# Four chained graph layers on one core: the list scheduler's priorities by kind and layer, with short holds

## Chip, cores and metric

One Trainium2 chip, one core. The metric is the device time of one execution in microseconds (us), the median of the runs. Lower is better. TensorE is called PE, VectorE DVE, ScalarE ACT, GpSimd POOL and SyncE SP in the profile.

## What is computed

Sixteen graphs of 512 nodes with 256 features pass through four layers. All is float32.

```python
# L0, gated message passing (4 edge labels)
mask = (adj[None] == labels[:, None, None, None]); weight = mask / (sum(mask, -1) + 1e-8)
agg = einsum('dbmn,bnh->bmdh', weight, hid)
out = relu(agg @ Wd.T + bd)
r = sigmoid(out @ Wri.T + hid @ Wrh.T + b); z = sigmoid(out @ Wzi.T + hid @ Wzh.T + b)
n = tanh(out @ Wni.T + bni + r * (hid @ Wnh.T + bnh))
x = layernorm((1 - z) * n + z * hid)
# L1, twice (1a, 1b): masked attention (one head, width 128), x = layernorm(x + (attn @ x) @ Wc.T)
# L2: masked attention (one head, width 256), x = layernorm(x + (attn @ (x @ Wv)) @ Wo + bo)
# L3: masked attention with 8 heads of width 32, x = layernorm(x + heads @ Wo + bo)
```

## The kernel before, in words

Each float32 product is made of three matmuls on a high and a low part (`terms3`). The low part of each operand is made by ACT (a copy that rounds) followed by DVE (a subtraction). All 16 graphs run on the one core, two at a time: graph b uses slot b % 2 of every buffer, and its loads wait for the heads of graph b - 2.

The work of a graph is a list of steps (`parts_of`, line 85). A step is a kind, with its layer, graph and number, on one engine: for instance `("S", ("3", b, h), it)` is a 128 x 512 tile of scores of head h. The kinds in order of the chain:

- front: `lab`, `adj` (loads of adjacency on POOL's queue), `label` (edge mask), `cnt` and `high` (counts; is there any label above 1), `rc` (four reciprocals), `x`, `xT` (splits), `agg` (neighbour sums), `more`, `wd` (message), `hn`, `r`, `in`, `z` (gates), `lt` (transposition), `ln0`, `norm0`
- each of the layers 1a, 1b and 2: `xt` (transposition of x, with `affine` on POOL beside it), `q`, `k`, `v`, four tiles of `S` (scores, softmax) and `T` (transposition of the probabilities and split), `pv` (two blocks), `ln`, `norm`
- layer 3: `xt`, `q`, `k`, `v`, `stack` (copies by SP's queue), 32 tiles of `S` and `T`, with `ov`, `ht`, `hx` per head or pair of heads, then `y` (two blocks), `ln`, `norm`, `affine`, `store`.

PSUM has eight banks: two for score tiles (`psS`), two for turned tiles (`psT`), four shared by all other groups in the order of use (`psG`, `GBANKS = 4`). A bank is taken again by every fourth group, once the group four places back has been read (`claim`, line 1290, and in the planner `reader`, line 254). The score tiles go through a ring of four SBUF buffers (`RING = 4`).

The order on each engine is made when the program is built, by a list scheduler (`schedule`, line 273). Each engine and graph has up to three lanes (S, T and main), whose steps keep their order. At each turn the scheduler takes, among the first steps of all lanes whose needs are planned, the one that can start first in its own clock. Among equals it takes the one with the greatest sum of `way` (the longest chain of work behind the step) and `urgency` (an offset by engine and kind, line 392). Durations and signal lags are a table in the source (`MM`, `LAG`, the numbers in `parts_of`; a full-width matmul is 0.232 us). A stretch in which DVE and POOL would share a port is kept clear for some kinds (`POOL_PORT`, `DVE_PORT`). Where the plan leaves PE idle for over 0.6 us (`GAP`), `FILL` records a number of matmuls, 0.65 of the gap (`SHARE`) at 0.232 us, and `keep_busy` (line 1361) issues them ahead of the next step on a bank that is free; nobody reads their results. The engines then run their lists in order, with semaphore waits between them.

Of the kernel before, what the change touches and what calls it, by code (L numbers as in the profile page):

```python
# [24 lines left out]
ACT = mybir.ActivationFunctionType  # L25
# [11 lines left out]
GBANKS, RING = 4, 4  # L37
# [24 lines left out]
for _name in BIAS:  # L62
    if _name == "r":
# [15 lines left out]
LAG = {("PE", "ACT"): 0.2, ("PE", "DVE"): 0.2, ("PE", "Pool"): 0.25, ("ACT", "PE"): 0.24, ("ACT", "DVE"): 0.14, ("ACT", "Pool"): 0.2,  # L79
       ("DVE", "PE"): 0.23, ("DVE", "ACT"): 0.12, ("DVE", "Pool"): 0.35, ("Pool", "DVE"): 0.1, ("Pool", "PE"): 0.2, ("SP", "PE"): 0.2}  # L80
# [163 lines left out]
def delay(producer, consumer, lag):  # L244

    (pe, p), (ce, c) = producer, consumer
    if (p[0], c[0]) == ("norm", "norm") and (pe, ce) == ("DVE", "ACT"):
        return -0.79 if p[1] == "0" else -0.53
    if (p[0], c[0]) == ("norm", "xt"):
        return -0.55  # L250
    return lag + (0.0 if pe == ce else LAG.get((pe, ce), 0.2))


def reader(step):

    kind = step[0]
    if kind == "more":
        return []
    if kind == "lt":
        return [("ACT" if step[2] else "DVE", ("norm", "0", step[1]))]  # L260
    return [("ACT" if kind in ("cnt", "wd", "hn", "r", "z", "ov") else "DVE", step)]


def opens(step):

    if step[0] == "more" or step[0] in ("wd", "lt") and step[2] == 0:
        return step[1]
    if step[:2] == ("q", "3") and step[3] == 1:
        return step[2]
    return None  # L270


def schedule(fill):

    engines = ("PE", "ACT", "DVE", "Pool", "SP")  # L280
    parts, todo, after = {}, {}, {}
    for b in range(CHAIN):
        for part in parts_of(b):
            kind = part[1][0]
            lane = todo.setdefault((part[0], b, kind if kind in ("S", "T") else "main"), [])
            if lane:
                after.setdefault(lane[-1][:2], []).append((part[:2], 0.0))
            lane.append(part)
            parts[part[:2]] = part
    for part in parts.values():  # L290
        for need in part[4]:
            after.setdefault(need, []).append((part[:2], delay(need, part[:2], parts[need][3])))
    rest = {}

    def way(p):

# [12 lines left out]
    at = dict.fromkeys(todo, 0)  # L309
    groups, scores, turned, taken, meeting, port = [], [], [], 0, None, []  # L310
    for _ in range(len(parts)):
        best = None
        for k, lane in todo.items():
            if at[k] == len(lane):
                continue
            e, b, _ = k
            _, step, us, lag, needs = lane[at[k]]
            needs = list(needs)
            if step[0] == "labels" and groups:
                needs += reader(groups[-GBANKS])  # L320
            if e == "PE":
                if meeting is not None and step != ("wd", meeting, 1):
                    continue
                if step[0] not in ("S", "T") and groups and opens(groups[-1]) not in (None, b):
                    continue

                if step[0] == "S":
                    needs += [("DVE", p) for p in scores[-2:-1]]
                elif step[0] == "T":
                    needs += [("DVE", p) for p in turned[-2:-1]]  # L330
                elif len(groups) >= GBANKS:
                    needs += reader(groups[-GBANKS])
            if e == "DVE" and step[0] == "S":

                if taken == len(scores) or scores[taken] != step:
                    continue
                if taken >= RING:
                    needs.append(("PE", ("T",) + scores[taken - RING][1:]))
            if any(p not in end for p in needs):
                continue  # L340
            start = max([free[e]] + [end[p] + delay(p, (e, step), parts[p][3]) for p in needs])
            if e == "DVE" and step[0] in DVE_PORT:
                start = max([start] + [to for a, to in port[-8:] if a <= start < to])
            key = (start, -way((e, step)) - urgency(e, step))
            if best is None or key < best[0]:
                best = (key, k, step, us, lag)
        (start, _), k, step, us, lag = best
        e = k[0]
        if e == "PE" and start - free[e] > GAP:

            free_from = []
            for kind, users, deep in (("S", scores, 2), ("T", turned, 2), ("G", groups, GBANKS)):
                if len(users) < deep:
                    continue
                last = reader(users[-deep]) if kind == "G" else [("DVE", users[-deep])]
                if all(p in end for p in last):
                    free_from.append((max(end[p] + delay(p, (e, step), 0.0) for p in last), kind, len(users)))
            since, kind, n = min(free_from, default=(start, None, 0))
            count = int((start - max(since, free[e])) * SHARE / MM)
            if count and since < start:  # L360
                fill[step] = (kind, n, count)
        free[e] = start + us
        end[e, step] = start + us
        if e == "Pool" and step[0] in POOL_PORT:
            port.append((start, start + us))
        at[k] += 1
        order[e].append(step)
        if e == "PE":
            (scores if step[0] == "S" else turned if step[0] == "T" else groups).append(step)
        taken += e == "DVE" and step[0] == "S"  # L370
        if step[0] == "labels":
            meeting = step[1]
        elif step[0] == "wd" and e == "PE" and step[2] == 1:
            meeting = None
    return order, groups

FRONT_FIRST = {
    "PE": {"T": 80, "hn": 40, "in": 20, "r": -20, "v": -20, "xt": 40},  # L380
    "ACT": {"S": -20, "v": -10},
    "DVE": {"T": 80, "high": 10, "more": 20, "norm": -10, "q": 80, "rc": -40, "x": -20, "xt": 10},
    "Pool": {"lab": 80},
}
HEADS_FIRST = {
    "PE": {"S": 10, "T": 80, "ht": 80, "ov": 40},
    "ACT": {"S": -20, "ht": -20, "k": 40},
    "DVE": {"ht": 10, "y": -10},
}


def urgency(e, step):
    kind = step[0]
    heads = kind in ("ov", "ht", "hx", "y") or (step[1][0] if kind in ("S", "T") else step[1]) == "3"
    return (HEADS_FIRST if heads else FRONT_FIRST).get(e, {}).get(kind, 0)


FILL = {}
ORDER, GROUPS = schedule(FILL)
SPLIT = ("agg", "wd", "xt", "q", "k", "v", "hx")  # L400
NUMBER = {k: n for n, k in enumerate(GROUPS)}
# [1174 lines left out]
```

## Time and profile before

| | us |
|---|---|
| median of 3 runs | 2579.68 (2578.35 to 2585.3) |
| profiled execution, whole | 2584.09 |
| profiled execution, span | 2582.3 |
| mean granted TensorE clock | 0.981 |
| PE busy, of it filler matmuls (line 1373) | 2391.9, of it 187.6 |
| DVE, ACT, POOL busy | 2003.8, 1537.3, 493.4 |

Busy time of matmuls is counted with overlaps left out. A group's row gives its count and busy time, and behind the bar the engine's idle time just before it with the engine that ended it. Windows are stretches of the span with the busy time of each engine in them.

### The profile page before, as it was taken

Reading aid. Unit: us, or ns where it says so; the run is one execution under the profiler, and the core shown is the slowest. Engines: PE = TensorE matmul, PEld = TensorE weight load, DVE = VectorE, ACT = ScalarE, POOL = GpSimd, SP = SyncE. Lnnn points to the kernel's source line nnn. Section 1 sums busy time; section 2 is a strip of 40 time slices with the busy share of each in tenths; the row PEclk is TensorE's granted clock in tenths of the full one; section 3 lists DMA queues with packets and bytes.
Section 4 is the critical chain, followed back from the end, with each engine's and each line's share of the span. In section 5 each row is a group of like instructions: output and inputs, shape, how many; then the busy total and the mean of one; then the engine's idle time right before and its main releaser. Section 6 shows DMA issues by size and latency. Waiting matters only on the chain.

```text
span 2582.3 us, 43589 instructions
## 1 busy us (share of the span) xinstructions
PE 2391.9 (93%) x14936; PEld 2053.0 (80%) x14936; DVE 2003.8 (78%) x5333; ACT 1537.3 (60%) x3347; POOL 493.4 (19%) x255
## 2 busy tenths in 40 slices
PE   4999999999989999999999999999999999999997
PEld 3788787887878877798777887788877888778875
DVE  5588887788877888778876788767887678877777
ACT  3446773467635775448754487445874467834676
POOL 2121012311122111320122210212012220123101
PEclk7999999999999999999999999999999999999999
DMA  5001320013200132002320023100231013200111
GB/s 180 1 1 31 76 66 10 1 38 77 60 9 1 44 77 54 9 1 51 76 47 9 10 49 81 44 1 17 54 78 34 1 26 72 60 25 1 32 45 41
DMA packets 76101, 102.67 MB, mean 40 GB/s; under 512 B 13792, under 2 KB 46560, under 8 KB 75488
## 3 DMA queue, kind: packets, MB, share of 16 engines
q1 hardware_dynamic: 58976, 82.91, 11.6%
q0 software_dynamic: 16896, 16.78, 4.2%
q8 instruction: 135, 2.21, 0.3%
q14 instruction: 94, 0.77, 0.1%
HBM read 57.69 MB, written 8.39 MB: 26 GB/s over the span
## 4 chain that ended last, share of the span: by engine, by line
PE 60%; DVE 25%; issue 5%; ACT 5%; DMA 1%; SPq 1%; POOL 0%; DVEq 0%; POOLq 0%; ACTq 0%
PE group_bank L1322 41%; PE transposed_bank L1328 8%; PE scores_bank L1322 7%; DVE probs L1238 4%; DVE probsT_low L1245 3%; DVE ln_stats L1059 2%; DVE one_over_count L1145 2%; DVE x_nodes L1065 2%; PE group_bank L1433 2%; DVE xT_low L1224 1%; PE group_bank L1403 1%; DVE q_low L1226 1%; ACT probs L1013 1%; PE group_bank L1328 1%; SPq L908 1%
## 5 line engine op out<-in xcount | busy, mean ns | idle before, releaser
L1013 ACT ACTIVATE probs<-probs,negated_row_max 128x512 f32<-128x512 f32 x704 | 509.4, 725 | 215.3 <-DVE negated_row_max L1238 211.3
L1245 DVE TENSOR_TENSOR probsT_low<-transposed_bank,probsT_high 128x512 fp32r<-128x512 f32 x704 | 469.6, 684 | 77.6 <-ACT probsT_high L1021 74.0
L1238 DVE CUSTOM_DVE_ANT_0 probs<-scores_bank,mask_bias 128x512 f32<-128x512 f32 x704 | 469.0, 683 | 68.8 <-PE scores_bank L1322 34.3
L1328 PE MATMUL transposed_bank<-identity,probs 128*128 128x128 f32 x2816 | 405.3, 275 | 30.3 <-DVE probsT_low L1245 20.7
L1021 ACT CAST probsT_high<-transposed_bank 128x512 fp32r<-128x512 f32 x704 | 395.7, 587 | 57.3 <-PE transposed_bank L1328 49.2
L1328 PEld LDWEIGHTS transposed_bank<-identity,probs 128*128 128x128 f32 x2816 | 324.3, 141 | 94.4 <-ACT probs L1013 37.4
L951 POOL TENSOR_TENSOR x_nodes<-x_nodes,rows_replicated 128x1024 f32<-128x1024 f32 x80 | 191.8, 2398 | 853.4 <-PE group_bank L1433 747.4
L1322 PE MATMUL group_bank<-probsT_low,v 128*128 128x256 f32 x1024 | 276.7, 302 | 0.1
L1322 PE MATMUL group_bank<-probsT_high,v 128*128 128x256 f32 x1024 | 258.9, 285 | 0.0
L1322 PE MATMUL group_bank<-v_low,probsT_high 128*128 128x256 f32 x768 | 220.1, 287 | 9.2 <-DVE probsT_low L1245 9.2
L1322 PE MATMUL group_bank<-xT_low,weights_high 128*128 128x512 f32 x512 | 206.3, 403 | 16.6 <-DVE xT_low L1224 16.5
L1322 PE MATMUL scores_bank<-stack_k,stack_q 96*128 96x512 f32 x512 | 211.0, 450 | 10.9 <-DMA stack_k<-q_high 2.9
L1322 PE MATMUL group_bank<-v_high,probsT_high 128*128 128x256 f32 x768 | 217.1, 283 | 0.0
L1322 PE MATMUL group_bank<-v_high,probsT_low 128*128 128x256 f32 x768 | 217.1, 283 | 0.0
L1322 PE MATMUL group_bank<-xT_high,weights_low 128*128 128x512 f32 x512 | 201.0, 393 | 0.0
L1322 PE MATMUL group_bank<-xT_high,weights_high 128*128 128x512 f32 x512 | 200.8, 392 | 0.0
L1322 PEld LDWEIGHTS group_bank<-probsT_high,v 128*128 128x128 f32 x1024 | 198.2, 194 | 1.4
L1322 PEld LDWEIGHTS group_bank<-probsT_low,v 128*128 128x128 f32 x1024 | 196.8, 192 | 1.6 <-issue 0.5
L1007 ACT ACTIVATE q_high<-group_bank,bias_columns 128x512 fp32r<-128x512 f32 x160 | 108.9, 685 | 148.6 <-PE group_bank L1322 128.1
L953 POOL TENSOR_TENSOR x_nodes<-x_nodes,rows_replicated 128x1024 f32<-128x1024 f32 x80 | 192.0, 2401 | 6.3
L1226 DVE SCALAR_TENSOR_TENSOR q_low<-group_bank,bias_columns,q_high 128x512 fp32r<-128x512 f32 x160 | 118.9, 747 | 81.0 <-ACT q_high L1007 80.1
L1322 PEld LDWEIGHTS group_bank<-v_low,probsT_high 128*128 128x128 f32 x768 | 146.7, 191 | 16.7 <-issue 14.9
(179 smaller groups left out, 5383.7 us busy)
## 6 DMA issues: line engine op xcount, KB each, us to landing
x_unsplit<-in_x SPq DMA_DIRECT2D x16, 512.0 KB, 4.1
x_features<-in_xT SPq DMA_DIRECT2D x16, 512.0 KB, 5.2
labels_T<-in_adjT POOLq DMA_DIRECT2D x16, 512.0 KB, 5.8
mask_bias<-in_adj POOLq DMA_DIRECT2D x16, 512.0 KB, 5.8
stack_q<-q_high SPq DMA_DIRECT2D x128, 64.0 KB, 2.0
stack_k<-q_high SPq DMA_DIRECT2D x128, 64.0 KB, 2.0
stack_q<-xT_high SPq DMA_DIRECT2D x128, 64.0 KB, 2.0
stack_k<-xT_high SPq DMA_DIRECT2D x128, 64.0 KB, 2.0
```

The source lines that it names most:

```text
L951: nc.gpsimd.tensor_mul(xi[s][:], xi[s][:], g).then_inc(affine.sem, 1)
L953: nc.gpsimd.tensor_add(xi[s][:], xi[s][:], beta).then_inc(affine.sem, 1)
L1007: a = nc.scalar.activation(high, gbank(k), ACT.Identity, bias=col)
L1013: nc.scalar.activation(ring(k), ring(k), ACT.Exp, bias=nmax[:, shift_col(k)], scale=-1.0, accum_out=rsum[:, slot(u[1]), u[2], it:it + 1]). ...
L1021: nc.scalar.copy(pth[slot(u[1])][:, :, it * P:(it + 1) * P], turned(k).rearrange("p (j i) -> p j i", j=NT)).then_inc(pt_hi.sem, 1)
L1059: mark(nc.vector.bn_stats(stats[:, s, it, :], src))
L1065: a = nc.vector.scalar_tensor_tensor(out=xi[s][:, it, :], in0=gbank(k)[:, j * D:(j + 1) * D], scalar=scale[:, it:it + 1], in1=xi[s][:, it, :],
L1226: a = nc.vector.scalar_tensor_tensor(out=low, in0=src, scalar=col, in1=f32(high), op0=ALU.add, op1=ALU.subtract)
L1238: nc.vector.tensor_tensor_reduce(out=ring(k), in0=psS[:, n % 2, :], in1=mbias[slot(b)][:, it, :], scale=1.0, scalar=HIGHEST, op0=ALU.add, ...
L1245: nc.vector.tensor_sub(ptl[slot(u[1])][:, :, o], turned(k).rearrange("p (j i) -> p j i", j=NT), f32(pth[slot(u[1])][:, :, o])).then_inc(pt ...
L1322: mm = nc.tensor.matmul(ps, a, b, start=(n == 0), stop=(n == len(terms) - 1))
L1328: mm = nc.tensor.transpose(ps[:, n * P:(n + 1) * P], src, ident[:])
```

## The change

Three things change in the scheduler; steps, instructions, buffers and semaphores stay. First, `urgency` no longer has two sets of small offsets by kind (one for the heads, one for all else) but one offset for each engine and for each kind with its layer. Second, `hold` is new: a step with a hold competes as if it could start so much earlier. Third, waits for a bank, a ring slot or a score tile's reader are kept apart as `claims`, and are costed with the lag between the engines alone.

```diff
-            needs = list(needs)
+            needs, claims = list(needs), []
             if step[0] == "labels" and groups:
-                needs += reader(groups[-GBANKS])
+                claims += reader(groups[-GBANKS])
 ...
-            start = max([free[e]] + [end[p] + delay(p, (e, step), parts[p][3]) for p in needs])
+            start = max([free[e]] + [end[p] + delay(p, (e, step), parts[p][3]) for p in needs] +
+                        [end[p] + (0.0 if p[0] == e else LAG.get((p[0], e), 0.2)) for p in claims])
 ...
-            key = (start, -way((e, step)) - urgency(e, step))
+            key = (start - hold(e, step), -way((e, step)) - urgency(e, step))
             if best is None or key < best[0]:
-                best = (key, k, step, us, lag)
-        (start, _), k, step, us, lag = best
+                best = (key, k, step, us, lag, start)
+        _, k, step, us, lag, start = best
 ...
-FRONT_FIRST = {
-    "PE": {"T": 80, "hn": 40, "in": 20, "r": -20, "v": -20, "xt": 40},
-    "ACT": {"S": -20, "v": -10},
-    "DVE": {"T": 80, "high": 10, "more": 20, "norm": -10, "q": 80, "rc": -40, "x": -20, "xt": 10},
-    "Pool": {"lab": 80},
+FIRST = {
+    "Pool": {"adj": 500, "affine0": -1450, "affine1a": 870, "affine1b": 60, "affine2": -380, "affine3": 1190, "lab": 210,
+            "xT": -490, "z": 380},
+    "DVE": {"S1a": 890, "S1b": 380, "S2": -40, "S3": 170, "T1a": 690, "T1b": -200, "T2": 1160, "T3": 730, "agg": 300,
+            "bias": 1090, "high": -350, "ht": 700, "hx": 590, "in": -50, "k1a": 1700, "k1b": 960, "k3": 520,
+            "label": 580, "labels": 560, "ln0": 1300, "ln1a": 450, "ln1b": 2560, "ln2": -830, "ln3": -850,
+            "more": -1700, "norm0": 120, "norm1a": 920, "norm1b": 1000, "norm2": -350, "norm3": -360, "pv1a": -130,
+            "pv1b": -1230, "pv2": -100, "q1a": 340, "q1b": 430, "q2": 40, "q3": -1090, "rc": -1320, "v1a": -150,
+            "v1b": 40, "v2": 520, "v3": -1270, "wd": 20, "x": -1520, "xt0": 60, "xt1a": -870, "xt1b": 540, "xt2": 490,
+            "y": -700, "z": -1240},
+    "PE": {"S1a": -60, "S1b": -150, "S2": 60, "S3": 90, "T1a": 870, "T1b": -680, "T2": 230, "T3": 920, "agg": -450,
+            "cnt": 790, "high": 760, "hn": 360, "ht": 480, "hx": -330, "in": -10, "k1a": -60, "k1b": -680, "k3": -210,
+            "lt": 620, "more": 1510, "ov": 460, "pv1a": -2090, "pv1b": 70, "pv2": -510, "q1a": -620, "q1b": 890,
+            "q2": 490, "q3": 60, "r": -580, "v1a": 450, "v1b": -600, "v2": -20, "v3": 90, "wd": -140, "xt0": 380,
+            "xt1a": -690, "xt1b": -80, "xt2": -250, "y": -1160, "z": -500},
 ...
+HOLD = {
+    "Pool": {"adj": 0.2, "affine0": 0.8, "affine1b": 0.1, "affine2": 0.2, "z": 0.1},
 ...
+    "PE": {"S1a": 0.2, "S2": 0.2, "T1a": 0.1, "T1b": 0.2, "T2": 0.3, "agg": 0.3, "cnt": 0.1, "high": 0.8, "hn": 0.2,
+            "hx": 0.1, "k1b": 0.1, "lt": 0.1, "more": 0.1, "pv1a": 0.2, "pv1b": 0.2, "q1b": 0.2, "q2": 0.2, "xt0": 0.8,
+            "xt1a": 0.3, "xt1b": 0.2, "xt2": 0.3},
 ...
+LAYERED = ("xt", "q", "k", "v", "pv", "ln", "norm", "affine")
+
+def group_of(step):
+    kind = step[0]
+    if kind in ("S", "T"):
+        return kind + step[1][0]
+    return kind + step[1] if kind in LAYERED else kind
 
 def urgency(e, step):
-    kind = step[0]
-    heads = kind in ("ov", "ht", "hx", "y") or (step[1][0] if kind in ("S", "T") else step[1]) == "3"
-    return (HEADS_FIRST if heads else FRONT_FIRST).get(e, {}).get(kind, 0)
+    return FIRST.get(e, {}).get(group_of(step), 0)
+
+def hold(e, step):
+    return HOLD.get(e, {}).get(group_of(step), 0.0)
```

The tables for ACT and DVE's holds are left out here; they have values of the same sizes.

## Rows read from the trace of the kernel before

**Rows 1.** The page's busy times: engine, us (share of span), instructions.
```profile
PE 2391.9 (93%) x14936; PEld 2053.0 (80%) x14936; DVE 2003.8 (78%) x5333; ACT 1537.3 (60%) x3347; POOL 493.4 (19%) x255
```

**Rows 2.** Windows: from:to, us, busy PE, PEld, DVE, ACT, POOL (instructions), clock, DMA share, GB/s.
```profile
0.00:60.00 60.00, 27.74 (x118) 21.98 (x118) 29.50 (x66) 21.89 (x41) 12.96 (x21) 0.77 0.62 193
1057.00:1165.00 108.00, 104.69 (x685) 93.41 (x684) 77.40 (x245) 47.38 (x95) 26.55 (x12) 1.00 0.00 1
1165.00:1250.00 85.00, 81.41 (x542) 69.69 (x541) 69.93 (x178) 66.93 (x157) 11.14 (x6) 1.00 0.28 61
1250.00:1333.00 83.00, 79.00 (x482) 66.03 (x481) 69.07 (x164) 61.21 (x136) 12.39 (x8) 0.98 0.29 73
1333.00:1371.00 38.00, 31.63 (x159) 26.20 (x158) 30.88 (x77) 14.64 (x29) 10.96 (x5) 0.96 0.04 15
```

**Rows 3.** Groups of PE by line: the filler matmuls on the three kinds of bank.
```profile
L1373 PE MATMUL scores_bank<-weights_high 128*128 128x512 f32 x277 | 79.6, 422 | 0.1
...
L1373 PE MATMUL transposed_bank<-weights_high 128*128 128x512 f32 x206 | 63.0, 409 | 2.3
...
L1373 PE MATMUL group_bank<-weights_high 128*128 128x512 f32 x161 | 45.0, 406 | 0.0
```

**Rows 4.** Waits of PE: line waited <- releaser: us in total, times, longest.
```profile
PE transposed_bank L1328 <- DVE probsT_low L1245: 20.7, 74, 0.7
PE group_bank L1322 <- DVE take_more L1150: 20.6, 7, 3.0
PE group_bank L1322 <- DVE xT_low L1224: 16.5, 23, 4.0
...
PE group_bank L1403 <- DVE q_low L1161: 13.9, 7, 2.0
PE group_bank L1433 <- DVE x_nodes L1106: 13.1, 18, 2.3
```

**Rows 5.** PE in order of time around 1333 us: start, us, what [idle before].
```profile
1332.70 4.04 PE L1373 MATMUL scores_bank<-weights_high 128*128 128x512 f32 x17
1339.68 0.54 PE L1322 MATMUL group_bank<-weights_low,q_high 128*128 128x256 f32 x1 [2.94 <-DVE take_more L1150]
...
1342.37 2.38 PE L1373 MATMUL scores_bank<-weights_high 128*128 128x512 f32 x8
1345.80 1.09 PE L1433 MATMUL group_bank<-identity,x_nodes 128*128 128x128 f32 x8 [1.06 <-DVE x_nodes L1106]
```

**Rows 6.** DVE and POOL in order of time in the same stretch.
```profile
1337.98 0.94 DVE L1145 RECIPROCAL one_over_count<-one_over_count 128x128 f32<-128x128 f32 x1
1338.84 0.62 DVE L1149 TENSOR_REDUCE n_above<-group_bank 1x1 f32<-1x512 f32 x1
...
1341.28 0.16 DVE L1091 SCALAR_TENSOR_TENSOR ln_newton<-ln_std,ln_rstd 128x4 f32<-128x4 f32 x1
...
1349.51 2.36 DVE L1091 SCALAR_TENSOR_TENSOR ln_newton<-ln_std,ln_rstd 128x4 f32<-128x4 f32 x1
...
1349.46 2.39 POOL L953 TENSOR_TENSOR x_nodes<-x_nodes,rows_replicated 128x1024 f32<-128x1024 f32 x1
```

**Rows 7.** The start: chain, POOL's queue, landing of mask_bias, DVE and PE in time.
```profile
38.08 13.48 DMA labels_T<-in_adjT
...
38.81 1.50 POOL L931 DMA_DIRECT2D mask_bias<-in_adj  x2
...
DMA to landing us min/median/max: 15.3/16.2/17.1
...
51.58 1.23 DVE L1139 TENSOR_SCALAR label_mask<-labels_T 128x2048 fp32r<-128x2048 bf16 x1 [1.59 <-DMA labels_T<-in_adjT]
...
62.11 0.47 PE L1322 MATMUL group_bank<-label_mask,x_low 128*128 128x512 f32 x1 [3.04 <-DVE x_low L1132]
```

**Rows 8.** Window behind that wait, columns as in rows 2.
```profile
1339.80:1346.00 6.20, 5.14 (x22) 4.37 (x23) 4.90 (x20) 1.02 (x2) 0.00 (x0) 0.73 0.00 0
```

More of the change, by code:

```diff
@@ L327, in schedule @@
                 if step[0] == "S":
-                    needs += [("DVE", p) for p in scores[-2:-1]]
+                    claims += [("DVE", p) for p in scores[-2:-1]]
                 elif step[0] == "T":
-                    needs += [("DVE", p) for p in turned[-2:-1]]
+                    claims += [("DVE", p) for p in turned[-2:-1]]
                 elif len(groups) >= GBANKS:
-                    needs += reader(groups[-GBANKS])
+                    claims += reader(groups[-GBANKS])
             if e == "DVE" and step[0] == "S":
@@ L337, in schedule @@
                 if taken >= RING:
-                    needs.append(("PE", ("T",) + scores[taken - RING][1:]))
-            if any(p not in end for p in needs):
+                    claims.append(("PE", ("T",) + scores[taken - RING][1:]))
+            if any(p not in end for p in needs + claims):
                 continue
-            start = max([free[e]] + [end[p] + delay(p, (e, step), parts[p][3]) for p in needs])
+            start = max([free[e]] + [end[p] + delay(p, (e, step), parts[p][3]) for p in needs] +
+                        [end[p] + (0.0 if p[0] == e else LAG.get((p[0], e), 0.2)) for p in claims])
             if e == "DVE" and step[0] in DVE_PORT:
                 start = max([start] + [to for a, to in port[-8:] if a <= start < to])
-            key = (start, -way((e, step)) - urgency(e, step))
+            key = (start - hold(e, step), -way((e, step)) - urgency(e, step))
             if best is None or key < best[0]:
-                best = (key, k, step, us, lag)
-        (start, _), k, step, us, lag = best
+                best = (key, k, step, us, lag, start)
+        _, k, step, us, lag, start = best
         e = k[0]
@@ L375, in schedule @@
     return order, groups
-FRONT_FIRST = {
-    "PE": {"T": 80, "hn": 40, "in": 20, "r": -20, "v": -20, "xt": 40},
-    "ACT": {"S": -20, "v": -10},
-    "DVE": {"T": 80, "high": 10, "more": 20, "norm": -10, "q": 80, "rc": -40, "x": -20, "xt": 10},
-    "Pool": {"lab": 80},
-}
[L385 to L388, printed above, removed]
-}
+FIRST = {
[19 rows of a table added]
+}
+HOLD = {
[12 rows of a table added]
+}
+LAYERED = ("xt", "q", "k", "v", "pv", "ln", "norm", "affine")
[4 more added lines that the diff above has]
+    return kind + step[1] if kind in LAYERED else kind
 def urgency(e, step):
-    kind = step[0]
-    heads = kind in ("ov", "ht", "hx", "y") or (step[1][0] if kind in ("S", "T") else step[1]) == "3"
-    return (HEADS_FIRST if heads else FRONT_FIRST).get(e, {}).get(kind, 0)
+    return FIRST.get(e, {}).get(group_of(step), 0)
+def hold(e, step):
+    return HOLD.get(e, {}).get(group_of(step), 0.0)
 FILL = {}
```

13 rows, old and new, of tables (FIRST, HOLD) are left out of this document.

## Prediction

> **What bounds the kernel now.** I read the busy shares first. TensorE (PE) is busy 93% of the span, VectorE (DVE) 78% [rows 1]. That looks like a TensorE-bound kernel, but the share is inflated: line 1373 is `keep_busy`, which runs matmuls on weights whose results nobody reads. The PE groups by line show 277 + 206 + 161 = 644 of them [rows 3]. A run of 17 takes 4.04 us, and one alone 0.39, so they start (4.04 - 0.39) / 16 = 0.228 us apart [rows 5]: 644 x 0.228 = 147 us are filler. TensorE's own idle time is 2582.3 - 2391.9 = 190 us [rows 1], of which 60 - 27.7 = 32 us lie in the first 60 us, which are mostly weight preparation and first loads [rows 2]. So behind the first 60 us the useful matmuls leave open 158 + 147 = 305 us, 12% of the time. This is the most that an order can win, if it changes no duration. It is never all to be had, since each graph is a chain of stages and only two graphs are in work (two slots).
>
> The stages of one pair of graphs (one period of the steady state, 314 us) are in [rows 2]. From 1057 both graphs are in the dense layers (PE busy 104.7 of 108 us); then come two head stages, one graph after the other (81.4 of 85, 79.0 of 83), in which DVE is busy 69.9 and 69.1 us, the highest share anywhere; then a stretch from 1333 in which one graph leaves the heads and the other is in the gated front: 31.6 of 38 us, the lowest share, fillers included. So the kernel is bound by TensorE with DVE close behind in the heads, and by latency where neither graph has a large block ready.
>
> The list of TensorE's waits names the latency: DVE `take_more` 20.6 us, DVE `xT_low` 16.5, DVE `q_low` 13.9, DVE `x_nodes` 13.1, the turned tiles (`probsT_low`) 20.7 [rows 4]. The first four are 64 us of the 158. Followed at one place: two fills of 17 and of 8 matmuls surround the second `y` block, which starts at 1339.68 after another 2.94 us on `take_more` [rows 5]. The `y` block needs nothing of `take_more`. It needs the PSUM bank that `high` of the younger graph holds, and `high` is read on DVE at 1338.84, behind the `rc` reciprocals of 0.94 us each, in among the layer norms [rows 6].
>
> **What the plan sees.** The order is computed in the kernel's source by a list scheduler with its own table of durations. A filler is put down only where the plan has a gap above 0.6 us, and it takes 0.65 of the gap at 0.232 us each. So 644 fillers stand for at least 644 x 0.232 / 0.65 = 230 us of planned gaps, against 305 us open in the trace. The plan sees about three quarters of what is lost, and at the right places (the fillers stand where the residual waits are, [rows 5]). An order that shortens the plan therefore shortens the run, unless it wins in what the plan doesn't see.
>
> **The change, part by part.** No instruction of the computation is added or taken away, so the useful matmuls and the 2003.8 us of DVE stay. The count of fillers changes with the gaps; a filler that goes costs or saves nothing by itself.
>
> *The tables.* `way` is the length of the chain behind a step, and neighbouring graphs differ in it by about half of 314 us. The old offsets (at most 80) only break near ties, so the older graph goes first. The new ones reach -2090 and +2560, several periods, so for most pairs of ready steps the kind decides and not the graph. On TensorE the large blocks `pv1a` (-2090), `y` (-1160), `r` (-580), `z` (-500), `agg` (-450) go last and transposes `T1a`, `T3` first: long independent blocks are kept back and lie in the latencies of the other graph, which is what the stretch at 1333 lacks. On DVE the layer norm (`ln1b` 2560, `ln0` 1300) and the tile steps go ahead of `rc`, `x`, `more`, `z` (-1240 to -1700). In the example the norm and `y` would no longer queue behind the reciprocals; but `high` is in one lane behind the same graph's four `rc`, so its bank is held longer, and only `y`'s new last place on TensorE hides that. Bounds: nothing, or the whole 305 us. I split by the waits: 64/158 = 40% of the open time, 122 us, belongs to the front, norm and bank waits, which depend on whose step DVE takes first. I take half of that, 61 us. Of the other 183 us (turned tiles, scores, ends of chains, whose producer and consumer follow each other in any order) I take 8%, 15 us. Sum: 76 us less.
>
> *The holds.* A step with a hold may be chosen up to 0.1 to 0.8 us ahead of its readiness, and its engine then stands idle by plan. On TensorE, the holds times the steps of a graph come to 11.1 us, x16 = 178 us if each were used in full; the other bound is a gain, as a critical step is not caught behind a large block (24 half-width matmuls, 2.9 us by the plan's 0.119). A wait of 0.2 us (the commonest hold) against such a block is a good exchange; I count it inside the 76 us and put nothing on top.
>
> *Claims.* Waits for a bank or a ring slot now count the engine's own lag and no longer the producer's special lag (-0.55 us for norm to `xt`). It changes only the plan's clock. Bounds from the rows: nothing, or the 13.1 us of TensorE's `x_nodes` waits [rows 4] either way; nearer to nothing, as the same steps have a true need beside the claim. I take 0.
>
> *The start.* GpSimd (Pool) issues lab 0, lab 1, adj 0, adj 1 now. With `adj` held 0.2 and its graph's `lab` before it in its lane, the new order at the first tie is lab 0, adj 0, lab 1, adj 1. The second `labels_T` lands 13.5 us after its issue at 38.08, and DVE takes it at 51.58; the reciprocals of graph 0 and TensorE's first `x_low` matmul at 62.11 stand behind it [rows 7]. The first `mask_bias` lands 15.3 to 17.1 us after an issue at 38.8 [rows 7], at 54.1 by the shorter one. If lab 1 takes that place in the queue, it costs 54.1 - 51.6 = 2.5 us, once; bounds 0 (the 16 DMA engines share, and order matters little) and 56 - 51.6 = 4.4 us. I take 2.5.
>
> **The clock.** After the fills and waits of 1332 to 1340 the granted clock averages 0.73 over the next 6.2 us [rows 8], a mixture of its levels of 2.4 and 1.2 GHz. Over the whole span it averages 0.98, so at most 2%, 50 us, hangs on the clock in the present order. I change nothing in the sum for it. The Trainium skill ("TensorE: Matmul & The Clock Gate", section "HAM oscillation — how this bites in real kernels") says that gaps of TensorE let its clock be halved, and that this is paid at each gap. By that rule an order with shorter but more numerous gaps, and so fewer fillers (none is put below 0.6 us), might lose on the clock part of what it wins. The trace agrees in this place, where the low clock follows the longest wait of the period.
>
> **Sum.** The profiled execution took 2584.1 us (span 2582.3), 4.4 above the median of 2579.7. 2584.1 - 76 + 2.5 = 2510.6, and on the median's scale **2506 us**, 2.9% less.
>
> **The rivals.**
>
> *Deeper gain: the graphs change their phase.* The two head stages follow each other directly, 85 and 83 us [rows 2], and 146 us pass without heads. If the kinds' order spreads them half a period apart, each head stage (DVE-bound) has dense layers of the other graph beside it, and about half of the 305 us goes: 2584.1 - 152 + 2.5 - 4.4 = 2430. For it: DVE has 15.1 and 13.9 us free in the two head stages. Against: slot reuse ties the next graph's load to the end of its slot's heads.
>
> *No change: the gaps only move.* `high` keeps its place behind `rc`, the bank is claimed by another block, and each gap reappears before `xt` or `wd`. Then 2579.7 + 2.5 less a few us: 2578. For it: five different waits of like size [rows 4], so one removed uncovers the next.
>
> *Slower: the front starves in the heads.* With `rc`, `x`, `more` and `z` at -1240 to -1700 on DVE and tile steps at +170 to +1160, the younger graph's front (its four `rc` alone are 3.8 us of DVE) waits whenever a tile step is ready. DVE has just 13.9 us free of 83 there. If the front isn't done at the end of the heads, a second stretch like that at 1333 to 1346 opens per pair, with its fills and waits: from 1332.7 to 1339.7 and from 1342.4 to 1345.8, 10.4 us, x8 = 83 us. With half of the gain kept (38 us) that is 2580 + 83 - 38 + 2.5 = 2627. It decides from 76 / 8 = 9.5 us lost per pair. Against: priorities act only among steps that are ready at the same time, so the 13.9 us that DVE has free would still go to the front.
>
> *Not seen by the plan: GpSimd beside DVE.* A 4-element `ln_newton` took 2.36 us at 1349.51 while GpSimd's 2.39 us addition ran from 1349.46; the like takes 0.16 [rows 6]. The scheduler knows this for six kinds, not for `ln`. With the norms now first on DVE, they may meet GpSimd's `affine` more or less often. A Pool block is 4.8 us per layer; one more such 2.2 us stall per graph on the chain is 16 x 2.2 = 35 us, which gives 2541 and lies in my forecast's own range.
>
> **How the numbers follow.** Chances: forecast 0.60 (2506, its own range 2460 to 2560), deeper gain 0.13, no change 0.12, slower 0.15. The range that should hold 8 in 10 goes from 2438 to 2590: it leaves out half of the deeper gain and nearly all of the slower case. A change within 0.3% (8 us) can't be told from none in this kernel: same 0.09 (most of the third case); faster 0.76; slower 0.15.
>
> **What would show it.** If right: fewer than 644 fillers by some 150; TensorE's waits on `take_more`, `x_nodes` and `xT_low` shrink together; the stretch between the heads and the dense layers shows above 34 of 38 us; `labels_T` lands last at about 54 us and the first `x_low` matmul starts at 64 to 65 us; useful matmul time is unchanged. Deeper gain: the stages no longer come as two head stages in a row. No change: as many fillers, at other steps. Starvation: DVE is busier in the heads and idler behind them, and the waits on `label_mask` or `x_low` grow. The sum fails most easily in its fraction, half of the front waits and 8% of the rest, which no row fixes.

## The result, and the profile after

The changed kernel takes 2416.05 us (median, 2410.0 to 2417.09) against 2579.14 us: a ratio of 0.9358, interval 0.9337 to 0.9379, 6.4% faster or 163 us. The forecast was 2506 with a range from 2438: right in sign, but its gain of 74 us is less than half of the measured one, and 2416 lies outside the range.

The page of the changed kernel, its part 1 (as in [rows 1]):

```profile
PE 2287.7 (95%) x14578; PEld 1981.4 (82%) x14593; DVE 1979.2 (82%) x5333; ACT 1534.3 (64%) x3347; POOL 502.1 (21%) x255
```

Its filler matmuls, from the groups of PE by line (as in [rows 3]):

```profile
L1410 PE MATMUL group_bank<-weights_high 128*128 128x512 f32 x191 | 54.3, 410 | 2.6 <-DVE x_nodes L1143 2.6
...
L1410 PE MATMUL scores_bank<-weights_high 128*128 128x512 f32 x96 | 28.3, 403 | 0.0
...
L1410 PE MATMUL transposed_bank<-weights_high 128*128 128x512 f32 x14 | 4.4, 396 | 0.0
```

There are 191 + 96 + 14 = 301 fillers, busy for 87.0 us, against 644 and 187.6. The span fell from 2582.3 to 2415.3, by 167.0 us in the profiled executions, and TensorE's account gives all of it: its idle time went from 190.4 to 2415.3 - 2287.7 = 127.6 (62.8 us), filler busy time fell by 100.6, and the busy time of all other matmuls moved from 2204.3 to 2200.7 (3.6). 62.8 + 100.6 + 3.6 = 167.0. DVE, ACT and POOL have the same instruction counts.

TensorE's waits in the changed kernel (as in [rows 4]):

```profile
PE group_bank L1359 <- DVE label_mask L1176: 16.9, 2, 15.3
...
PE transposed_bank L1365 <- DVE probsT_low L1282: 9.2, 33, 0.6
PE group_bank L1359 <- DVE q_low L1263: 9.1, 8, 1.2
...
PE group_bank L1359 <- DVE take_more L1187: 5.0, 7, 0.9
...
PE group_bank L1470 <- DVE x_nodes L1143: 3.0, 12, 0.4
```

`take_more` went from 20.6 to 5.0 us, `x_nodes` from 13.1 to 3.0, `probsT_low` on the turned bank from 20.7 to 9.2, and TensorE's wait for `xT_low` is gone from the list. `label_mask` at the top is the wait for the first loads of graphs 0 and 1, at the start (15.3 and 1.5 us).

Where the time was won is seen best in the stages of one period. The windows below are cut at the first score tile of the heads of graph 6, the first one of graph 7, the last one of graph 7, and the first one of graph 8. The tiles are found by their place in the order of DVE's `probs` instructions. First the kernel before, columns as in [rows 2]:

```profile
1172.00:1247.00 75.00, 72.10 (x494) 62.92 (x495) 62.25 (x159) 60.00 (x142) 8.77 (x6) 1.00 0.27 56
1247.00:1311.00 64.00, 59.92 (x368) 49.17 (x367) 58.00 (x149) 53.17 (x124) 8.00 (x4) 0.97 0.30 74
1311.00:1485.00 174.00, 163.97 (x999) 142.73 (x997) 126.74 (x355) 76.95 (x150) 43.97 (x21) 0.99 0.07 17
```

Then the changed kernel:

```profile
1098.00:1171.00 73.00, 70.86 (x479) 61.59 (x478) 64.18 (x176) 59.69 (x141) 11.14 (x6) 1.00 0.23 52
1171.00:1249.00 78.00, 74.53 (x469) 63.45 (x468) 70.19 (x172) 60.72 (x139) 10.65 (x6) 1.00 0.29 68
1249.00:1388.00 139.00, 135.13 (x861) 118.42 (x863) 110.33 (x315) 69.02 (x137) 40.50 (x18) 1.00 0.08 21
```

A period of two graphs takes 290 us instead of 313. The stretch of the heads didn't shrink. It grew from 139 to 151 us, and the heads of graph 7 from 64 to 78, with DVE busier there (70.2 instead of 58.0 us). What shrank is the stretch without heads: 174 to 139 us. So the heads now carry work that used to follow them. In the order lists of the two sources it can be named: between the first head tile of graph 7 and the last `ht` of its heads, TensorE does 20 groups of graph 8 instead of 13 (a group is a step of the main lane, without tiles). The seven further ones are the last gates (`in`, `z`), `lt` twice, the two `xt` in front of layer 1a and the first `q` of layer 1a. Layer 1a of graph 8 starts 15 us behind the heads of graph 7 (1264 against 1249) and no longer 50 us (1361 against 1311). The two graphs kept their phase: the heads of graph 7 start 75 us behind those of graph 6 before and 73 us after.

The stretch of 38 us behind the last head tile holds 35.3 us of TensorE's work; the prediction had named "above 34 of 38 us" as a sign:

```profile
1249.00:1287.00 38.00, 35.30 (x222) 30.04 (x224) 36.47 (x99) 17.54 (x36) 8.84 (x4) 1.00 0.17 43
```

The start came out as forecast in kind. In the changed kernel, POOL's queue, DVE and the first `x_low` matmul (as in [rows 7]):

```profile
35.63 0.96 POOL L961 DMA_DIRECT2D labels_T<-in_adjT  x1 [29.55 <-POOLq L632]
36.59 0.76 POOL L968 DMA_DIRECT2D mask_bias<-in_adj  x1
37.33 0.76 POOL L961 DMA_DIRECT2D labels_T<-in_adjT  x1
...
53.09 2.49 POOL L973 TENSOR_TENSOR xT_low<-x_features,xT_high 128x1024 fp32r<-128x1024 f32 x1 [14.26 <-ACT xT_high L1004]
...
52.13 1.23 DVE L1176 TENSOR_SCALAR label_mask<-labels_T 128x2048 fp32r<-128x2048 bf16 x1 [3.52 <-DMA labels_T<-in_adjT]
53.27 2.85 DVE L1177 TENSOR_SCALAR label_above<-labels_T 128x2048 bf16<-128x2048 bf16 x1
...
65.60 0.47 PE L1359 MATMUL group_bank<-label_mask,x_low 128*128 128x512 f32 x1 [1.56 <-DVE x_low L1169]
```

The first `mask_bias` now goes ahead of the second `labels_T`, and the first `x_low` matmul starts at 65.60 instead of 62.11, though the load of graph 0 was issued 1.5 us earlier. In the kernel before, that load and the second `label_above` were:

```profile
37.11 1.72 POOL L924 DMA_DIRECT2D labels_T<-in_adjT  x2 [30.96 <-POOLq L595]
...
52.73 0.69 DVE L1140 TENSOR_SCALAR label_above<-labels_T 128x2048 bf16<-128x2048 bf16 x1
```

### The profile page after: what moved, and what is told of

Its sections match the earlier page's. It is cut to its first block, busy times and chain, and to the rows that moved or that the text cites. A ratio compares the mean times of both kernels' runs of the same rounds, so it can differ in the third digit from the quotient of the medians.

```text
span 2415.3 us, 42888 instructions
## 1 busy us (share of the span) xinstructions
PE 2287.7 (95%) x14578; PEld 1981.4 (82%) x14593; DVE 1979.2 (82%) x5333; ACT 1534.3 (64%) x3347; POOL 502.1 (21%) x255
## 3 DMA queue, kind: packets, MB, share of 16 engines
q8 instruction: 132, 2.16, 0.4%
## 4 chain that ended last, share of the span: by engine, by line
PE 73%; DVE 15%; ACT 5%; issue 4%; DMA 1%; POOL 0%; SPq 0%; POOLq 0%; ACTq 0%; DVEq 0%
PE group_bank L1359 48%; PE scores_bank L1359 10%; PE transposed_bank L1365 9%; DVE probsT_low L1282 3%; DVE probs L1275 3%; PE group_bank L1470 2%; ACT probsT_high L1058 1%; PE group_bank L1440 1%; DVE ln_stats L1096 1%; PE group_bank L1365 1%; DVE one_over_count L1182 1%; ACT probs L1050 1%; ACT x_nodes L1034 1%; DVE label_mask L1176 1%; DVE x_nodes L1102 1%
## 5 line engine op out<-in xcount | busy, mean ns | idle before, releaser
L1282 DVE TENSOR_TENSOR probsT_low<-transposed_bank,probsT_high 128x512 fp32r<-128x512 f32 x704 | 463.3, 683 | 84.6 <-ACT probsT_high L1058 82.0
L988 POOL TENSOR_TENSOR x_nodes<-x_nodes,rows_replicated 128x1024 f32<-128x1024 f32 x80 | 192.3, 2404 | 1386.2 <-PE group_bank L1470 1092.2
L1365 PE MATMUL transposed_bank<-identity,probs 128*128 128x128 f32 x2816 | 397.3, 276 | 15.3 <-DVE probsT_low L1282 9.2
L990 POOL TENSOR_TENSOR x_nodes<-x_nodes,rows_replicated 128x1024 f32<-128x1024 f32 x80 | 200.1, 2502 | 6.3
L1359 PE MATMUL scores_bank<-stack_k,stack_q 96*128 96x512 f32 x512 | 190.3, 431 | 10.1 <-DVE negated_row_max L1275 6.9
```

What stands on the lines that cost most here:

```text
L988: nc.gpsimd.tensor_mul(xi[s][:], xi[s][:], g).then_inc(affine.sem, 1)
L990: nc.gpsimd.tensor_add(xi[s][:], xi[s][:], beta).then_inc(affine.sem, 1)
L1282: nc.vector.tensor_sub(ptl[slot(u[1])][:, :, o], turned(k).rearrange("p (j i) -> p j i", j=NT), f32(pth[slot(u[1])][:, :, o])).then_inc(pt ...
L1359: mm = nc.tensor.matmul(ps, a, b, start=(n == 0), stop=(n == len(terms) - 1))
L1365: mm = nc.tensor.transpose(ps[:, n * P:(n + 1) * P], src, ident[:])
```

## The experiments

Three theories. A, overlap: the gain is the next graph's chain carried beside the heads. B, local order (the prediction's): the gain is norms and tiles ahead of the reciprocals on DVE. C, a fitted set: the parts of the change are worth little or less than nothing alone, and one number can lose everything. A and C don't exclude each other.

**The end of the front behind the heads** (everything else new):

```diff
-        add("PE", ("lt", b, ip), 0.47, ("DVE", ("z", b, 1)))
+        add("PE", ("lt", b, ip), 0.47, ("DVE", ("z", b, 1)), ("PE", ("ht", b - 1, 3)) if b >= SLOTS and b % 2 == 0 else None)
```

> The new kernel with one more need in the plan: in each even graph from graph 2 on, the transposition `lt` at the end of the front may come on TensorE only behind the last `ht` of the heads of the graph before. Everything that the new order has placed between (lt, xt0, the first q of layer 1a: five groups behind the gates) leaves the head stage; no wait is added on the chip beyond the order. Theory A (overlap): the new order wins because it carries the next graph's chain from the gates to the first q beside the head stage, so that layer 1a starts 15 us behind the heads and not 50. Then this kernel gives back about half of the 163 us, 2480 to 2510. Theory B (local order): the win is that layer norm and tiles go ahead of the reciprocals on VectorE and TensorE waits less for take_more, x_nodes and xT_low. Then this costs a latency of some us in a few places, below 30 us in all, 2420 to 2445.

Measured: 2504.67 us (2503.14 to 2506.12), ratio to before 0.970 (0.9678 to 0.9722). 89 us of the 163 are gone again. That is theory A's number (2480 to 2510), and not B's (2420 to 2445). Beside the heads of graph 7 lie 15 groups of graph 8 instead of 20. The stages, cut as above (graphs 6, 7, 8):

```profile
1134.00:1207.00 73.00, 70.86 (x480) 61.52 (x479) 64.22 (x176) 59.68 (x141) 11.13 (x6) 1.00 0.23 52
1207.00:1285.00 78.00, 75.13 (x452) 64.19 (x451) 68.29 (x161) 60.01 (x139) 10.64 (x6) 0.96 0.29 67
1285.00:1440.00 155.00, 147.28 (x913) 128.97 (x914) 116.87 (x331) 70.73 (x140) 39.62 (x18) 0.98 0.08 19
```

The heads are as in the changed kernel, 73 and 78 us; only the stretch behind them grew, from 139 to 155. And the wait that the prediction had put on DVE's order came back without any change of DVE's priorities:

```profile
PE group_bank L1470 <- DVE x_nodes L1143: 29.8, 15, 4.4
...
PE group_bank L1359 <- DVE take_more L1187: 5.5, 7, 0.9
```

In the period shown, TensorE in order of time behind the heads:

```profile
1294.53 4.93 PE L1410 MATMUL scores_bank<-weights_high 128*128 128x512 f32 x20
...
1303.55 1.97 PE L1470 MATMUL group_bank<-identity,x_nodes 128*128 128x128 f32 x8 [4.09 <-DVE x_nodes L1143]
```

While the norm of the front of graph 8 runs, TensorE has 20 fillers and a wait, 9.0 us in all, and no matmul that is used. `take_more` stays low. So the `x_nodes` wait depends on what runs beside the norm. But the norm itself is longer here too. On DVE, from its first step to its last:

```profile
1293.70 1.42 DVE L1096 BATCH_NORM_STATS2 ln_stats<-group_bank 128x6 f32<-128x256 f32 x4
...
1295.65 0.95 DVE L1182 RECIPROCAL one_over_count<-one_over_count 128x128 f32<-128x128 f32 x1
...
1302.51 0.99 DVE L1143 TENSOR_SCALAR x_nodes<-group_bank,ln_mean_var,ln_rstd 128x256 f32<-128x256 f32 x2
```

and in the changed kernel:

```profile
1246.16 1.41 DVE L1096 BATCH_NORM_STATS2 ln_stats<-group_bank 128x6 f32<-128x256 f32 x4
...
1251.54 0.99 DVE L1143 TENSOR_SCALAR x_nodes<-group_bank,ln_mean_var,ln_rstd 128x256 f32<-128x256 f32 x2
```

That is 8.8 us against 5.4, with all four `rc` of the other graph in among the norm's steps and none in the changed kernel; in the kernel before it is 13.1 us with three of them. So of the 13 us that a period loses here, up to 3.4 can be norm and reciprocals meeting on DVE, the prediction's local picture. DVE's offsets don't decide that alone: with the old offsets on DVE and the overlap kept (below) no `rc` falls into the norm either, and it takes 5.0 us.

**The whole front behind the heads**: the same need on `cnt`.

```diff
-    add("PE", ("cnt", b), 4 * MM, ("DVE", ("label", b)))
+    add("PE", ("cnt", b), 4 * MM, ("DVE", ("label", b)), ("PE", ("ht", b - 1, 3)) if b >= SLOTS and b % 2 == 0 else None)
```

> As the run with lt behind the heads, but with the first TensorE step of the front, cnt: the whole front of each even graph (20 groups of TensorE instead of the last seven) comes behind the heads of the graph before. That run cost 89 us for the last steps, 12.6 us for each of 7 places. Theory A (time follows how far the chain gets beside the heads): a further loss of 50 to 120 us, 2555 to 2625. If only the hand-over at the end of the heads mattered, 2500 to 2520.

Measured: 2559.1 us (2558.46 to 2560.51), ratio 0.9915 (0.9898 to 0.9932). The stages:

```profile
1177.00:1229.00 52.00, 50.51 (x349) 42.39 (x348) 49.19 (x133) 48.38 (x119) 6.36 (x4) 1.00 0.32 70
1229.00:1281.00 52.00, 48.70 (x340) 41.23 (x338) 49.78 (x135) 46.47 (x114) 5.52 (x3) 1.00 0.39 90
1281.00:1488.00 207.00, 197.96 (x1175) 168.98 (x1175) 145.84 (x395) 95.06 (x183) 49.23 (x23) 0.99 0.07 18
```

With no front of the even graph beside them the heads take just 52 us each, with DVE busy 49 of 52, and the rest takes 207. Three points lie in one order: 20, 15 and 0 groups of the next even graph beside the heads give 2416, 2505 and 2559 us, with 139, 155 and 207 us behind them. Of these three, the heads alone are the fastest where the whole is slowest. The third point isn't pure: in its plan the odd graph too has less of its own work beside the heads of the even one (9 groups instead of 16 between the first head tile of graph 6 and its last `ht`). And the order holds among these three alone: the kernel before has 13 groups there and takes 2579.

**Only the claims** (old offsets, no holds, claims at the engines' lag). `old_urgency` is the old function on the old tables; its lines are left out here and below.

```diff
+HOLD = {}
 ...
 def urgency(e, step):
+    if e in ('PE', 'ACT', 'DVE', 'Pool'):
+        return old_urgency(e, step)
     return FIRST.get(e, {}).get(group_of(step), 0)
```

> Only the third part of the change: bank and ring claims are costed with the engines' lag alone, the old tables of offsets and no holds. Theory A and B alike: within 10 us of before, 2570 to 2590, since a claim's cost only moves the plan's clock by tenths of a us. If it were the claims that won, it would lie near 2416.

Measured: 2568.42 us (2566.24 to 2570.34), ratio 0.9943 (0.9926 to 0.9961). A small gain of 0.6%, just below the 2570 to 2590 that was expected; the waits on `take_more` and `xT_low` stay at 20.5 and 17.0 us.

**The new kernel without holds**:

```diff
+HOLD = {}
```

> The new kernel without any hold. If the offsets carry the gain (as the prediction counted it, with nothing for the holds), about 2430. If offsets and holds are one fitted set, the chain of ties that leads to the overlap breaks and most of the gain goes: 2540 to 2600, with as many fillers as before (600 to 750).

Measured: 2641.2 us (2639.2 to 2644.59), ratio 1.0228 (1.0204 to 1.0251), with 737 fillers. Slower than before, and above the interval that theory C had named (2540 to 2600). The heads of graphs 5 to 8 start at 990, 1196, 1308 and 1512, neither in close pairs nor evenly.

**The new kernel with the old costing of claims**:

```diff
-                        [end[p] + (0.0 if p[0] == e else LAG.get((p[0], e), 0.2)) for p in claims])
+                        [end[p] + delay(p, (e, step), parts[p][3]) for p in claims])
```

> The new offsets and holds, but claims costed in the old way. If the claims' costing is worth nothing, as predicted, about 2416 to 2420. If the tables fit only the clock for which they were chosen, the order falls out of its pattern and the time is 2550 to 2620.

Measured: 2706.13 us (2705.13 to 2711.72), ratio 1.0487 (1.046 to 1.0514). This too is above the interval of the fitted set, 2550 to 2620. The part that is worth 0.6% with the old tables is worth 290 us with the new ones. The phase is other than in all kernels so far: the heads of graphs 5, 6, 7, 8 start at 999, 1164, 1329 and 1492, evenly. This is the arrangement that the prediction had as its deeper gain, and it is slower than the kernel before.

**One number on TensorE** (in its table; the rest of the line stays):

```diff
-    "T3": 920
+    "T3": 0
```

> The new kernel with one number changed: on TensorE the offset of the heads' transpositions T3 from 920 to 0. Theory A in its robust form (any table that prefers the heads' tiles gets the overlap): a small loss, below 30 us. Theory C (the set is fitted as a whole and one decisive number loses the pattern): slower than the kernel before, 2600 to 2780, with 650 to 800 fillers.

Measured: 2757.69 us (2755.0 to 2760.26), ratio 1.0677 (1.0655 to 1.0698), with 381 + 302 + 63 = 746 fillers. Even phase again (heads at 1026, 1190, 1357, 1522).

**One number on DVE** (again the rest of the line stays):

```diff
-    "rc": -1320
+    "rc": 0
```

> The new kernel with VectorE's offset of rc at 0 instead of -1320: the single number that the prediction's example turned on. Theory B: the waits on take_more and x_nodes come back (about 20 us each) and nothing else, 2450 to 2480. Theory C (a fitted set): the pattern breaks and the loss is out of proportion, 2600 to 2720.

Measured: 2710.58 us (2708.2 to 2711.22), ratio 1.0499 (1.048 to 1.0518). Even phase (997, 1166, 1332, 1495). Its stages, cut at the first and last head tile of graph 5 and of graph 6 in turn, and the head of TensorE's waits:

```profile
997.00:1074.00 77.00, 72.11 (x478) 59.87 (x477) 64.20 (x179) 58.15 (x138) 10.39 (x5) 1.00 0.19 41
1074.00:1166.00 92.00, 80.98 (x453) 67.56 (x453) 63.74 (x152) 37.20 (x72) 20.29 (x10) 0.94 0.13 30
```

```profile
PE scores_bank L1359 <- DVE q_low L1263: 47.4, 10, 6.6
PE group_bank L1359 <- DVE q_low L1263: 27.4, 20, 2.7
PE group_bank L1359 <- DVE xT_low L1261: 24.7, 30, 4.2
```

In the stretch of 92 us between two heads TensorE is busy 81.0, with a clock of 0.94. In this order list a graph has its work from the end of layer 1b to the projections of layer 3 there, beside the front of the next one, and TensorE waits for the split of `q` and of `xT`, 99.5 us in these three rows. The phase holds the three slowest kernels. That the phase itself costs the time, and not what else differs in these orders, isn't shown.

**The old offsets with the new holds** (and the new costing of claims):

```diff
 def urgency(e, step):
+    if e in ('PE', 'ACT', 'DVE', 'Pool'):
+        return old_urgency(e, step)
     return FIRST.get(e, {}).get(group_of(step), 0)
```

> The old offsets with the new holds and the new costing of claims. Without holds this kernel took 2568 us. If the holds have a value of their own, they win 10 to 20 us here (2548 to 2558); if they are of use only with the tables they were made for, 2565 to 2600.

Measured: 2609.11 us (2604.58 to 2612.6), ratio 1.0102 (1.0079 to 1.0124): the holds lose 41 us where they are put on the tables that they weren't made for (2568.4 without them), and win 225 us on those that they were (2641.2 without). It was expected at 2565 to 2600 if the holds are of use only with their own tables. The stages, cut as above:

```profile
1178.00:1266.00 88.00, 84.09 (x559) 72.22 (x559) 70.35 (x191) 62.97 (x146) 11.23 (x6) 0.98 0.24 51
1266.00:1342.00 76.00, 71.28 (x435) 59.08 (x435) 63.18 (x157) 57.52 (x130) 10.52 (x6) 1.00 0.25 62
1342.00:1502.00 160.00, 150.91 (x928) 129.97 (x927) 120.05 (x345) 73.95 (x146) 41.43 (x19) 0.99 0.07 18
```

This run sets a limit to theory A. It has 19 groups of graph 8 beside the heads of graph 7, nearly as many as the changed kernel, and the stretch behind them is short (160 us), but the heads take 164 us instead of 151, and TensorE waits 44.4 us for `x_nodes`. How far the chain gets beside the heads doesn't decide by itself: what it costs in the heads counts as well.

**The old offsets on DVE alone**:

```diff
 def urgency(e, step):
+    if e in ('DVE',):
+        return old_urgency(e, step)
     return FIRST.get(e, {}).get(group_of(step), 0)
```

> The new kernel with the old offsets on VectorE alone (its holds and all other engines stay new). The prediction put the gain on VectorE's order: norms ahead of the reciprocals. By that all but 15 us of the gain would go, 2560 to 2580. By theory A it depends on whether the front still gets beside the heads: TensorE's and ScalarE's offsets decide that too, and a good part of the gain stays, 2440 to 2500.

Measured: 2467.3 us (2466.2 to 2471.85), ratio 0.9563 (0.9544 to 0.9583). Theory A had named 2440 to 2500, the prediction's local order 2560 to 2580. All of DVE's new offsets together are worth 51 us in the new kernel; TensorE's waits on `x_nodes` and `take_more` come back in part:

```profile
PE group_bank L1491 <- DVE x_nodes L1164: 19.5, 22, 2.2
...
PE group_bank L1380 <- DVE take_more L1208: 11.6, 6, 1.9
```

The phase and the overlap stay (1a of graph 8 starts at 1293, 21 us behind the last head tile of graph 7). Beside the run with `rc` alone this is the sharpest sign of theory C: the whole table taken back costs 51 us, one number of it 295 us.

**The order of the first loads**:

```diff
 ORDER, GROUPS = schedule(FILL)
+_pool = ORDER["Pool"]
+_pool[0:4] = [("lab", 0), ("lab", 1), ("adj", 0), ("adj", 1)]
```

> The new kernel with the first four loads on GpSimd's queue in the order of the old one (lab 0, lab 1, adj 0, adj 1). In the new kernel the second labels_T landed 14.8 us after its issue (13.5 before), and the first x_low matmul started at 65.6 us against 62.1, though the loop's first load was issued 1.5 us earlier: 5.0 us later relative to it. Also label_above took 2.85 us, while GpSimd's xT_low ran from 53.09. If the order of the loads is the cause of all, the first x_low matmul comes 3 to 5 us earlier and the median is 3 to 5 us lower. If the transfers share the DMA engines whatever the order, below 1 us.

Measured: 2410.68 us (2408.89 to 2416.38), ratio 0.9339 (0.9321 to 0.9357). The median is 5.4 us below that of the changed kernel (3 to 5 were expected), and the intervals of the two ratios overlap, so the times alone don't tell the two kernels apart. The trace shows the place, DVE, POOL and PE in order of time:

```profile
48.88 1.23 DVE L1178 TENSOR_SCALAR label_mask<-labels_T 128x2048 fp32r<-128x2048 bf16 x1 [0.77 <-DMA labels_T<-in_adjT]
50.02 0.69 DVE L1179 TENSOR_SCALAR label_above<-labels_T 128x2048 bf16<-128x2048 bf16 x1
...
52.48 4.77 POOL L975 TENSOR_TENSOR xT_low<-x_features,xT_high 128x1024 fp32r<-128x1024 f32 x2 [13.32 <-ACT xT_high L1006]
...
60.18 0.47 PE L1361 MATMUL group_bank<-label_mask,x_low 128*128 128x512 f32 x1 [2.55 <-DVE x_low L1171]
```

`label_mask` starts 3.25 us earlier (48.88 for 52.13), and `label_above` takes 0.69 and not 2.85 us, and is over before POOL's `xT_low` starts. Together 5.4 us, as measured at the first `x_low` matmul (60.18 for 65.60). It is the lowest median of all runs.

**No fillers, new and old**:

```diff
 ORDER, GROUPS = schedule(FILL)
+FILL.clear()
```

> The new kernel without its 301 filler matmuls; they compute nothing that is read. If the fillers hold up TensorE's clock, it falls in more stretches: mean granted clock 0.95 to 0.97 and 20 to 50 us slower. If not, within 5 us.

> The kernel before without its 644 fillers. More and longer idle stretches than the new kernel, so the clock falls more often: mean 0.90 to 0.95 and 50 to 120 us slower, if fillers hold the clock; within 5 us if they don't. The difference to the same step on the new kernel tells how much of the 163 us the clock could explain.

Measured: the new kernel 2438.69 us (2435.06 to 2439.13), ratio 0.9438 (0.9419 to 0.9457), mean granted clock 0.970 for 0.987. The kernel before 2641.96 us (2640.43 to 2652.85), ratio 1.0243 (1.0216 to 1.0269), clock 0.940 for 0.981. The fillers save 22.6 us in the new kernel and 60 to 63 us in the old one; without them the change would be worth 203 us. TensorE's busy time for the matmuls that are used grows without the fillers, from 2200.7 to 2246.9 us in the new order and from 2204.3 to 2303.2 in the old one. The Trainium skill ("TensorE: Matmul & The Clock Gate", section "HAM oscillation — how this bites in real kernels") has idle gaps halve the clock, and the traces agree: with the same order and more idle time (190.4 for 127.6 us in the new one) the mean clock falls. The prediction's fear, that fewer fillers would cost clock, is answered by the clock of the changed kernel: it rose from 0.981 to 0.987 with half the fillers.

## Why the prediction was wrong, point by point

**What bounds the kernel** was read rightly in the main. 305 us were open behind the first 60 us (158 idle, 147 of fillers), and the gain came out of these. After, the same account gives 127.6 idle, less the 60 - 25.9 = 34 of the first 60 us:

```profile
0.00:60.00 60.00, 25.87 (x105) 19.94 (x106) 29.00 (x62) 22.08 (x41) 11.39 (x21) 0.72 0.62 193
```

That leaves 94, and 301 x 0.228 = 69 us of fillers: 163 us are open, 142 less. Two readings were off. By the head tiles the two head stages of the kernel before run from 1172 to 1311, not from 1165 to 1333, so 174 us and not 146 pass without heads. And DVE's 2003.8 us didn't stay: they fell to 1979.2.

**The step that failed is the term of the tables**: "I take half of that, 61 us", of the front waits, and 8% of the rest, 76 us together. It measured 142 us in the same units, 47% of the open time and not 25%. I priced each gap as a local wait that another choice on DVE would shorten, at half of its length. The first experiment shows that in the new order 89 of the 163 us hang on five groups of the next graph lying beside the heads: behind the heads the norm has nothing beside it and meets the reciprocals, and the whole stretch gets longer. And I kept the share of "ends of chains" at 8%, since neither producer nor consumer can be moved; but what lies beside them can, as the 9.0 us without a used matmul in that experiment show. The other 74 us are not taken apart by a run, and their cause stays open. The run that gives back the 89 still has them, with just two groups more of the next even graph beside the heads than the kernel before (15 and 13): its heads take 151 instead of 139 us, the stretch behind them 155 instead of 174. A part may be the norm, 8.8 us there and 13.1 in the kernel before: 4.3 us in each of 7 periods are 30 us, an estimate that takes all of it to lie on the chain.

**What the plan sees** was put at three quarters of the loss, and the step that would have put a number on it is missing. The scheduler is part of the source and can be run without the chip. In the source of the kernel before its plan ends at 2480 us, in that of the changed kernel at 2331: 149 us less. With 149 in place of the 76 the sum gives 2433. The plan's length ranks nearly all the orders of this study: 2331, 2390 (old offsets on DVE), 2411 (`lt` behind the heads), then 2467 (old offsets with holds), 2480 (before), 2485 (only claims) and 2486 (front behind), then 2508 (no holds), 2529 (old claims), 2534 (`rc`) and 2603 (`T3`). Only the four from 2467 to 2486 don't stand in the order of their times (2609, 2579, 2568 and 2559).

**DVE's order.** The example (norms and `y` ahead of `rc`) was right as to `take_more`: 20.6 to 5.0 us. But all DVE offsets together, taken back in the new kernel, cost 51 us, a third of the gain, and `take_more` stays low in the experiment that loses 89. The norm does come free of the reciprocals, as forecast (13.1 to 5.4 us), but it stays free with the old offsets on DVE.

**The holds at 0.** Wrong in both directions: the new kernel is 225 us slower without them, the old offsets are 41 us slower with them. **The claims at 0**: 13 us by themselves, 290 us in the new kernel. Costing the parts one by one and adding them was the wrong form for this change. The losses of the single runs don't add up to the gain: 225 and 290 us for two parts of a change that is worth 163.

**The start**: forecast 2.5 us, bounds 0 to 4.4; measured 5.4, outside them. The order of the loads was read rightly, and its part was 3.25 by the run that takes it back; the second `labels_T` was taken at 52.13 and not at 54, since the loads were issued 1.5 us earlier. The rest, 2.16 us, is `label_above` running beside POOL's `xT_low`, a case of "GpSimd beside DVE" that I had looked for only in the layer norms. There it became rarer: the longest of the 240 `ln_newton` took 2.37 us before and 0.17 in the changed kernel.

**The fillers**: 150 fewer forecast, 343 fewer measured. The count follows the time only outside the even phase: 301, 479, 515, 677 and 737 fillers go with 2416, 2467, 2505, 2559 and 2641 us in the runs with new tables. The three kernels in even phase break the order: 667, 682 and 746 go with 2706, 2711 and 2758 us. The sentence that a filler which goes "costs or saves nothing by itself" was wrong for a filler taken out of the same order: without fillers both kernels are slower, by 23 and 60 us.

**The rivals.** The deeper gain had nearly the right time, 2430, and the wrong mechanism, so that its number came near is luck: the heads are 73 us apart as before, and the three kernels that did spread them evenly are the slowest of all. The room below 2438 was too small. No change, the gaps only moving, is refuted by 343 fewer fillers. Starvation of the front, the slower rival, didn't come: DVE is busier in the heads (70.2 of 78 us) and the front gets through further. The two runs with one number changed show that a slower outcome, by 5 to 7%, was near in the space of tables, but with the even phase and not by starvation.

## What to carry to other kernels

In a pipeline of two jobs, look for the stage that leaves an engine room and ask how far the next job's latency chain gets beside it: a stage that becomes longer can shorten the period. Price an order by the period and its stages, and by the length of the scheduler's own plan, not by the waits at single places; a wait shows the place where cover is missing and not what would cover it. Priorities of a greedy scheduler, its holds and its costing are one set: take them over or test them together, and expect that a single changed number may cost more than the set has won.

## What was not expected of the hardware

A 128 x 2048 comparison in bf16 on DVE took 2.85 us beside a GpSimd subtraction of 2.49 us, and 0.69 us without it, in kernels that differ only in the order of four loads. The fillers' worth: 644 matmuls that compute nothing save 60 us or more; without them the clock averages 0.940 in place of 0.981.
